# State-space scan: the logarithm's remainder summed by TensorE, and 240 instead of 192 columns multiplied by GpSimd

## The edit

The share of GpSimd grows from 192 to 240 columns. GpSimd's subtraction is dropped: ScalarE forms minus_one = 1 - plus, and TensorE adds small and minus_one as two products in place of the one with rest_e. These two now open each sum (sum_rest_e, in states 9 and 11), and the two of sum_logs close it (in states 10 and 11). On ScalarE, plus moves from state 8 to 6, one from 9 to 8, and the logarithm from 6 to 9.

```diff
-POOL_SHARE = 192
+POOL_SHARE = 240
...
-        DT, SIZE, SMALL, LOG, PLUS, ONE, REST_E = (1, 2), (2, 3), 5, 6, 8, 9, 10
+        DT, SIZE, SMALL, PLUS, ONE, LOG, LOGS = (1, 2), (2, 3), 5, 6, 8, 9, 10
...
-            def sum_logs(q, i):
+            def sum_rest_e(q, i):
                 if i == 0:
                     pe.wait_ge(bc_split, (q + 1) * HALVES)
                 else:
                     pe.wait_ge(delta_done, q * HALVES + i)
+                pe.wait_ge(one_done, q + 1)
+                nc.tensor.matmul(ps_prep[:, :], ident, small[:, bank(i)], start=True, stop=False)
+                nc.tensor.matmul(ps_prep[:, :], ident, minus_one[:, bank(i)], start=False, stop=False)
+
+            def sum_logs(q, i):
                 pe.wait_ge(log_done, q + 1)
-                nc.tensor.matmul(ps_prep[:, :], ident, log1[:, bank(i)], start=True, stop=False)
-                nc.tensor.matmul(ps_prep[:, :], ident, pos[:, bank(i)], start=False, stop=False)
-
-            def sum_rest_e(q, i):
-                pe.wait_ge(rest_e_done, q + 1)
-                nc.tensor.matmul(ps_prep[:, :], ident, rest_e[:, bank(i)], start=False, stop=True).then_inc(delta_summed, 1)
+                nc.tensor.matmul(ps_prep[:, :], ident, log1[:, bank(i)], start=False, stop=False)
+                nc.tensor.matmul(ps_prep[:, :], ident, pos[:, bank(i)], start=False, stop=True).then_inc(delta_summed, 1)
...
                     if s in DELTA:
-                        sum_logs(j + 1, DELTA.index(s))
-                    if s == REST_E:
-                        sum_rest_e(j + 1, 0)
+                        sum_rest_e(j + 1, DELTA.index(s))
+                    if s == LOGS:
+                        sum_logs(j + 1, 0)
                     if s == DELTA[1]:
-                        sum_rest_e(j + 1, 1)
+                        sum_logs(j + 1, 1)
...
-                nc.scalar.activation(one[:, :], plus[:, :], ACT.Copy, bias=-1.0).then_inc(one_done, 1)
+                nc.scalar.activation(minus_one[:, :], plus[:, :], ACT.Copy, bias=1.0, scale=-1.0).then_inc(one_done, 1)
...
-            def prep_rest_e(q):
-                one_due, summed_due = worked_out(pool, q + 1), worked_out(pool, q * HALVES)
-                pool.wait_ge(start, 1)
-                pool.wait_ge(one_done, one_due)
-                pool.wait_ge(delta_summed, summed_due)
-                nc.gpsimd.tensor_tensor(rest_e[:, :], small[:, :], one[:, :], ALU.subtract).then_inc(rest_e_done, 1)
```

More of the change, by code:

```diff
@@ L453, in state_scan @@
         mag, pos, small, log1 = (sb(n, [P, STEP]) for n in ("mag", "pos", "small", "log1"))
-        plus, one, rest_e = (sb(n, [P, STEP]) for n in ("plus", "one", "rest_e"))
+        plus, minus_one = (sb(n, [P, STEP]) for n in ("plus", "minus_one"))
         hi, mid = sb("hi", [96, STEP], BF16), sb("mid", [96, STEP], BF16)
@@ L469, in state_scan @@
         exp_small, plus_done, one_done, log_done = (sem(n) for n in ("exp_small", "plus_done", "one_done", "log_done"))
-        rest_e_done, delta_summed, delta_done, dx_done = (sem(n) for n in ("rest_e_done", "delta_summed", "delta_done", "dx_done"))
+        delta_summed, delta_done, dx_done = (sem(n) for n in ("delta_summed", "delta_done", "dx_done"))
         bc_done, raw_done, hi_done, rest_done = (sem(n) for n in ("bc_done", "raw_done", "hi_done", "rest_done"))
@@ L628, in _ @@
             for i in range(HALVES):
+                sum_rest_e(0, i)
                 sum_logs(0, i)
-                sum_rest_e(0, i)
             pe.wait_ge(bc_split, HALVES)
@@ L709, in prep_small @@
             def prep_small(q):
-                act.wait_ge(rest_e_done, q)
+                act.wait_ge(delta_summed, q * HALVES)
                 act.wait_ge(abs_done, (q + 1) * HALVES)
@@ L890, in _ @@
             pool.wait_ge(start, 1)
-            prep_rest_e(0)
             prep_dx(0)
@@ L911, in _ @@
                     drives(u % STATES, j * (STATES // RING) + u // RING, j + u // STATES)
-                    if s == REST_E:
-                        prep_rest_e(j + 1)
                     if s == DX:
```

## The program it belongs to

```python
dts = einsum(x_dbl[:, :, :DT_RANK], dt_w) + dt_b
delta = jax.nn.softplus(dts)
def step(h, inp):
    d, u, b, c = inp
    dA = jnp.exp(d[..., None] * A)
    h = dA * h + (d * u)[..., None] * b[:, :, None, :]
    y = jnp.sum(h * c[:, :, None, :], axis=-1)
    return (h, y)
```

## Where the time went without the edit

| | us |
|---|---|
| time, median of 3 | 8262.51 |
| the profiled execution's own time | 8266.04 |
| its span | 8264.2 |
| VectorE scan, L923, x1025 | 2408.7 busy, 2350 ns each |
| GpSimd drive, L854, x1027 | 2418.0 busy, 2355 ns each |
| GpSimd share of C, L886, 192 columns, x1025 | 606.8 busy, 592 ns each |
| ScalarE decay halves, L769, x2053 | 1399.1 busy, 682 ns each |
| TensorE sum over states, L620, x4104 | 1989.6 busy, 599 ns each |
| TensorE spreading of C, L608, x2052 | 618.6 busy, 383 ns each |

### Profiler output for the unedited kernel

How to read it: one execution, slowest core, us unless ns; L and a number is a source line. 1 busy time by engine, 2 the same in 40 slices (tenths; PEclk the granted TensorE clock), 3 DMA queues, 4 the chain that set the end, 5 groups by cost and what they waited for, 6 DMA issues and landing times. The chain is left out here.

```text
span 8264.2 us, 140390 instructions
## 1 busy us (share of the span) xinstructions
PE 6999.0 (85%) x42304; PEld 2637.2 (32%) x42304; DVE 7067.2 (86%) x7056; ACT 5293.7 (64%) x7973; POOL 3674.9 (44%) x2645
## 2 busy tenths in 40 slices
PE   6768888888888888888755489999999999999777
PEld 2223333333333333333222223232222322232344
DVE  5559999999999999999845588989888888988788
ACT  3346666666666666666554278888888888888422
POOL 0029999999999999999700000000000000000266
PEclk9989999999999999999877699999999999999999
DMA  3336666666566656666645410101101010100122
GB/s 115 120 122 206 204 202 200 207 203 206 197 206 206 204 199 205 205 203 203 210 171 180 141 33 14 37 26 31 31 25 31 20 37 17 38 26 27 48 66 67
DMA packets 554087, 1010.08 MB, mean 122 GB/s; under 512 B 88298, under 2 KB 321130, under 8 KB 553482
## 3 DMA queue, kind: packets, MB, share of 16 engines
q1 hardware_dynamic: 553756, 1005.35, 37.0%
HBM read 847.82 MB, written 157.25 MB: 122 GB/s over the span
## 5 line engine op out<-in xcount | busy, mean ns | idle before, releaser
L1641 DVE TENSOR_REDUCE at_top<-at_ring 128x2 f32<-128x1024 f32 (+2 forms) x2384 | 2610.0, 1129 | 356.7 <-PE at_ring L1464 222.3
L1588 ACT ACTIVATE at_weights<-at_ring,d 128x1024 f32<-128x1024 f32 (+3 forms) x2304 | 2384.0, 1041 | 518.6 <-PE at_ring L1487 313.5
L923 DVE TENSOR_TENSOR_SCAN ss_h<-ss_ps_decay,ss_carry,ss_drive 128x1024 f32<-128x1024 f32 x1025 | 2408.7, 2350 | 94.8 <-POOL ss_drive L854 57.0
L854 POOL TENSOR_TENSOR ss_drive<-ss_b_sb,ss_dx 128x1024 f32<-128x1024 f32 x1027 | 2418.0, 2355 | 0.1
L769 ACT ACTIVATE ss_ps_decay<-ss_delta,d 128x512 f32 (+1 forms) x2053 | 1399.1, 682 | 1072.1 <-DVE ss_h L923 1072.1
L620 PE MATMUL ss_ps_y<-ss_hc,c 128*128 128x512 f32 x4104 | 1989.6, 599 | 104.9 <-POOL ss_hc L886 104.7
L1634 POOL TENSOR_TENSOR at_o_out<-at_o_sb,at_inverse 128x512 f32<-128x512 f32 x64 | 81.3, 1270 | 3564.1 <-DMA at_inverse<-shares 3564.1
L1535 PE MATMUL at_ps_o<-at_weights,at_v_sb 128*32 128x256 f32 (+2 forms) x16896 | 1372.5, 397 | 14.7 <-ACT at_weights L1588 13.9
L932 DVE TENSOR_TENSOR ss_hc<-ss_h,ss_ps_c 128x832 f32<-128x832 f32 x1025 | 1046.9, 1021 | 41.2
L1474 PE MATMUL at_ring<-at_k_sb,at_q_sb 48*128 48x512 f16 (+3 forms) x4768 | 906.2, 379 | 183.6 <-DVE at_top L1641 47.5
L620 PEld LDWEIGHTS ss_ps_y<-ss_hc,c 128*128 128x128 f32 x4104 | 759.2, 190 | 850.7 <-issue 382.3
(11 more groups left out here) (205 smaller groups left out, 6265.0 us busy)
## 6 DMA issues: line engine op xcount, KB each, us to landing
ss_b_sb<-b_rows SPq DMA_DIRECT2D x1031, 512.0 KB, 3.7
ss_c_sb<-b_rows SPq DMA_DIRECT2D x1028, 96.0 KB, 3.4
cb_y<-scan_out SPq DMA_DIRECT2D x20, 2048.0 KB, 10.5
ss_x_in<-scan_in SPq DMA_DIRECT2D x66, 512.0 KB, 4.7
scan_in<-cf_dir SPq DMA_DIRECT2D x16, 2048.0 KB, 11.6
scan_out<-ss_y_sb SPq DMA_DIRECT2D x64, 512.0 KB, 4.6
ex_att<-attended SPq DMA_DIRECT2D x68, 256.0 KB, 2.7
at_v_sb<-values SPq DMA_DIRECT2D x65, 256.0 KB, 2.9
```

The lines of the kernel that those rows point to most:

```text
L854: nc.gpsimd.tensor_tensor(drive[:, n % RING, :], b_sb[:, n % RING, :], dx[:, ds(half(q), STEP)], ALU.mult).then_inc(driven, 1)
L923: nc.vector.tensor_tensor_scan(h[:, n % KEPT, :], decay_of(n), drive[:, n % RING, :], initial=carry[:, ds(((q % SCAN_CHUNKS + SCAN_CHUNKS ...
L1588: nc.scalar.activation(weights[:, x % 2, p, :, off:BANK], ring[place][:, :].rearrange("p (e q) -> p e q", q=BANK)[:, :, off:BANK], ACT.Exp ...
L1641: nc.vector.reduce_max(top[:, :, p, t, kk], ring[slot][:, :].rearrange("p (e q) -> p e q", q=BANK)[:, :, 0:width], AX.X).then_inc(maxed, 1)
```

## A guess before measuring

VectorE sets the pace in the scan; TensorE's two extra products add 96 us, or about 60 us were the shorter multiply fully usable. Forecast 8355 us, range 8312 to 8376, slower by over 0.2% at 0.88.

## Measured

The edit cost 1.3% of the run time.

The changed kernel takes 8372.04 us (median of 4 runs, 8369.32 to 8375.31) beside 8264.35 us before in the same comparison: a ratio of 1.0128, 95% interval 1.0113 to 1.0143. That is 107.7 us more, or 1.68 us in each of the 64 chunks.

What follows compares the result with a forecast made beforehand.

Steps and rivals of the forecast that it cites:

- The stall: TensorE, states 10 and 11: two more fp32 products, 1.71 us, hold VectorE up about 1.5 us in each chunk, +96 us.
- VectorE can't use its 0.05 us: VectorE's multiply, 48 columns shorter: most of at most 51 us won't come, as the scan needs ScalarE's late decay half.
- VectorE sets the pace, with scan and multiply back to back: In the scan: a scan of 2.35 us and a multiply of 1.02 us, 16 times a chunk, 64 chunks.
- TensorE, which is full in exactly these states: States 10 and 11, where the sum moves to TensorE: one fp32 product holds it 0.86 us, at most 0.2 us slack.
- The other side: Product order in states 9 to 11 hides the extra two, VectorE gains 0.05 us a state: 8211 us; faster, chance 0.07.

## Looking back

### Why the prediction was right, and where it was off

**The main cause.** The change adds two fp32 products a chunk to TensorE (matmuls with an identity, each adding one term of delta), and the row of products in state 11 grows from three to four, so that it ends 1.67 us later against VectorE's scan of state 13. Behind it come the spreading of C for state 13 and ScalarE's copy of delta, and both are late: VectorE's multiply of state 13 waits 1.59 us for the spreading, 101.7 us in the profiled execution, and the next scan starts 5.03 us after the one before it instead of 3.37. That is 1.66 us a chunk, 106 of the 107.7 us lost. With one of the four products left out of each sum (delta then lacks 1 - plus) the multiply's wait was 0.24 us and the kernel took 8280.04 us. With the new sums alone, and the share at its old 192 columns, it took 8370.10 us, as much as with both parts of the change (8372.04).

**The stall: right, a little too small.** The prediction said that two products of 0.86 us, less at most 0.2 us of slack, hold VectorE up by 1.5 us a chunk, 96 us. It took the slack from the recorded end of the spreading. But the multiply starts 0.69 us after the spreading's start when it waits for it, and had started 0.81 us after it, so the slack was 0.12 us. It also left out the second path from the products to the scan: ScalarE copies the second half of delta when its sum is done, and only behind this copy forms the late half of the decay that the next scan needs. This path had no slack at all, and it ended last: the scan started 0.92 us after that decay's start, as in every ordinary state, but 1.09 us after the multiply's start. Two products of 1.67 us with next to no slack make the measured 1.66 us. The term was under-sized by about a tenth, and the time lay inside the range, 4 us below its upper end. An earlier spreading of C alone would by these rows not have saved the time; no run tests that.

**VectorE can't use its 0.05 us: right, for a reason that the prediction had only half.** It said that the scan waits for the late half of the decay, 0.10 + 0.92 us after the scan before it, so that a shorter multiply brings next to nothing. In the changed kernel the multiply takes 0.97 us instead of 1.02, and the scans of ordinary states, those outside state 13 and the start of a chunk, are still 3.37 us apart; taking the 48 columns back changed nothing (8370.10 against 8372.04 us). In a kernel that leaves out one product of each sum and 256 of the 512 columns of the late decay half, a state went from 3.37 to 3.27 us, and the time to 8166.64 us from the 8280.04 us with the product alone left out. In that kernel the same 48 columns made 44 us (8210.83 us with 192 columns on GpSimd).

**The step that failed: VectorE sets the pace, with scan and multiply back to back.** It came from rows without idle time between multiply and scan. But when the decay is early, the scan starts 0.94 us after the start of a multiply of 832 columns, and in the kernel before it started after 0.99. So in an ordinary state each scan there was already held by ScalarE by 0.05 us, without a trace of it in the idle column. The conclusion for this change was the same. But an estimate made by the same reading, of what 256 columns less of decay are worth, came out at half (50 to 65 us expected, 113 measured): an ordinary state gained 0.10 us instead of 0.05, and the states at a chunk's start, which the estimate had left out, gained 45 us.

**"TensorE, which is full in exactly these states": right for the states, not for the chunk.** In the kernel before, TensorE waited for VectorE's multiply 409 times in 2800 us, ahead of the spreading of C:

```profile
PE ss_ps_c L608 <- DVE ss_hc L932: 218.9, 409, 0.8
```

With its other waits that is 319.8 us, or 6.3 us in a chunk of 54.8 us, by recorded times in which the ends of matmuls are modelled; the change needs 1.71 us. With the last two products moved to state 12, the multiply of state 13 did not wait, and that of state 14 waited the 0.37 us that the spacing gives. Those kernels still lost (8517.32 us; 8475.87 us with delta x formed after GpSimd's share of state 13), because delta's second half then reached GpSimd a state later: it stood idle for 4.50 and 3.43 us a chunk, and TensorE behind it for 3.26 and 3.38 us, after which its granted clock was down to 0.50. What was missing was a place for the products that delays neither the spreading of C nor the delta that ScalarE and GpSimd need. That there is one has not been shown.

**The other side.** The prediction's strongest way to a faster kernel (8211 us) needed the order of the products to hide two of them, and the multiply's 0.05 us to count. Neither came about: the scan of state 14 came 1.66 us late, and an ordinary state still took 3.37 us.

### What to carry to other kernels

Work moved to an engine with idle time must fit between two of its instructions that others wait for: find the distance between these deadlines, and count the moved work against the slack of that stretch, here 0.12 us, not against the busy share. Do it for every chain that starts at the moved work; here a second one, over a copy on ScalarE, had no slack. Before an instruction is shortened on the engine that looks busiest, look for a second chain that ends at the same start; here a ScalarE step that began when the scan ended. When a transfer of work fails at one place, moving it later may only make the next consumer late.

### What the runs showed that was not expected

An engine can wait without an idle time in the profile. With the decay cut short the scan's start followed the multiply's length: 0.94 us after the start of a multiply of 1.02 us, 0.89 after one of 0.97, each time 0.08 us before its recorded end. In the kernel before the change it started 0.03 us before that end, and this smaller overlap already was a wait of 0.05 us in an ordinary state. The Trainium skill, in Perfetto Trace Analysis, section "Optimizing Scalar/DVE Operations", says that the write-acknowledgement half of an instruction's latency overlaps with the next instruction. An overlap of 0.08 us fits that; that this part of the record is the acknowledgement no run here shows.

A wait can slow down the engine that has waited. Where TensorE had stood idle for 3.26 us, with the products moved to state 12, its granted clock fell from 1.00 to 0.50, and an fp32 product took 1.56 us to the next start instead of 0.86.

The order of the same six products ahead of a deadline counts as well: 2, 1, 3 over three states left 0.12 us of slack, and 1, 2, 3 made a wait of 0.24 us, since the idle time of an early state cannot be used later.
